# First stage of an attention and expert-routing kernel: x issued ahead of the constants, lambda moved later, transposes placed between projections, squares moved to ScalarE

## The diff under test

Sync issues the first four x tiles, then the nine constants, then the other x tiles. GpSimd clears s_zero first, waits until tiles 2 and 3 of x have landed, and then issues the three weight loads of head 0. Lambda is cut in pieces that stand inside VectorE's pair loop (sums after the statistics of pair 1, difference in pair 2, copy in pair 3), with its exponential on ScalarE behind the first two applies. TensorE transposes tiles 0 to 3, makes lambda's matmul, and then one tile's transposes (tile i + 4) ahead of each projection group i, with the bounds after every second group from the fourth on. The eight squares of k and q are ScalarE activations instead of VectorE multiplications, and ScalarE's order is eviction, apply, eviction, square. VectorE takes the maxima inside the pair loop where it can.

```diff
--- before.py
+++ after.py
@@ -248,11 +248,13 @@
     PRO = [(c, k, m) for c in range(4) for k in range(2) for m in range(2)] + [(0, 2, 0), (0, 2, 1)]
 
     def pro_sync(y):
+        for i in range(4):
+            y.dma_start(s_xs[i][:], xre[i]).then_inc(x_ld[i // 2], 16)
         for dst, src in [(s_identf, identf), (s_identb, identb), (s_ones, onesb), (s_j, jc),
                          (s_lq[0], lq1), (s_lq[1], lk1), (s_lq[2], lq2), (s_lq[3], lk2)]:
             y.dma_start(dst[:], src[:]).then_inc(c_ld, 16)
         y.dma_start(s_rmsc[:], rmss[:]).then_inc(c_ld, 16)
-        for i in range(NT):
+        for i in range(4, NT):
             if i >= 14:
                 y.wait_ge(n_xn, i - 13)
             y.dma_start(s_xs[i % 14][:], xre[i]).then_inc(x_ld[i // 2], 16)
@@ -262,29 +264,15 @@
                         s_zero[:]).then_inc(z_st, 16)
 
     def pro_gpsimd(g):
+        g.memset(s_zero[:], 0.0).then_inc(z_set, 1)
+        g.wait_ge(x_ld[1], 32)
         for k, w in enumerate([wk, wq, wv]):
             g.dma_start(s_w[k][:], w.ap()[0]).then_inc(w_ld[k], 16)
-        g.memset(s_zero[:], 0.0).then_inc(z_set, 1)
 
     def pro_vector(v):
         v.memset(s_eps[:], EPS)
         v.memset(s_r1b[:], SUM_EXP * math.log(2.0))
         v.memset(s_onf[:], 1.0)
-        v.wait_ge(c_ld, 16 * 9)
-        v.tensor_mul(s_lt[0][:], s_lq[0][:], s_lq[1][:])
-        v.tensor_mul(s_lt[1][:], s_lq[2][:], s_lq[3][:])
-        v.drain()
-        v.reduce_sum(s_l[:, 0:1], s_lt[0][:], AX.X)
-        v.reduce_sum(s_l[:, 1:2], s_lt[1][:], AX.X).then_inc(lam_v, 1)
-        v.tensor_scalar_mul(s_rmsc[:], s_rmsc[:], 1.0 - LAM_INIT)
-        v.wait_ge(lam_s, 1)
-        v.tensor_sub(s_l[:, 0:1], s_l[:, 0:1], s_l[:, 1:2])
-        v.drain()
-        v.tensor_scalar_add(s_l[:, 0:1], s_l[:, 0:1], LAM_INIT)
-        v.drain()
-        v.tensor_scalar(s_ld[:], s_identf[0:H, 0:H], s_l[:, 0:1], None, ALU.mult).then_inc(lam_v, 1)
-        v.wait_ge(lam_t, 1)
-        v.tensor_copy(s_lam[:], pS[1][:, 0:H])
         for P in range(8):
             v.wait_ge(x_ld[P], 32)
             if P >= 2:
@@ -299,26 +287,48 @@
                 v.bn_aggr(mv[:, 2 * u:2 * u + 2], bn[:, u * 12:u * 12 + 12])
             v.drain()
             v.tensor_scalar_add(rs[:], mv[:, 1:4:2], EPS).then_inc(n_var, 1)
+            if P == 1:
+                lam_sums(v)
             if P >= 1:
                 pro_shift(v, P - 1)
             if P >= 2:
                 pro_evict(v, 2 * P - 4)
                 pro_evict(v, 2 * P - 3)
+            if P == 2:
+                lam_diff(v)
+            if P == 3:
+                v.wait_ge(lam_t, 1)
+                v.tensor_copy(s_lam[:], pS[1][:, 0:H]).then_inc(lam_v, 1)
+            if P >= 6:
+                pro_max(v, P - 6)
         pro_shift(v, 7)
-        for i in range(12, 16):
-            pro_evict(v, i)
-
-        for i in range(8):
-            c, k = divmod(i, 2)
-            v.wait_ge(p_ev, 4 * c + 2 * k + 2)
-            src = s_k[0][:, c * 1024:(c + 1) * 1024] if k == 0 else s_q[:, c * 1024:(c + 1) * 1024]
-            v.tensor_mul(s_psq[i][:], src, src).then_inc(sq2, 1)
-            if i >= 2:
-                pro_max(v, i - 2)
-        pro_max(v, 6)
-        pro_max(v, 7)
+        pro_evict(v, 12)
+        pro_evict(v, 13)
+        pro_max(v, 2)
+        pro_evict(v, 14)
+        pro_evict(v, 15)
+
+        for i in range(3, 8):
+            pro_max(v, i)
         bound_product(v, 0)
         bound_bias(v, 0)
+
+    def lam_sums(v):
+        v.wait_ge(c_ld, 16 * 9)
+        v.tensor_mul(s_lt[0][:], s_lq[0][:], s_lq[1][:])
+        v.tensor_mul(s_lt[1][:], s_lq[2][:], s_lq[3][:])
+        v.drain()
+        v.reduce_sum(s_l[:, 0:1], s_lt[0][:], AX.X)
+        v.reduce_sum(s_l[:, 1:2], s_lt[1][:], AX.X).then_inc(lam_v, 1)
+        v.tensor_scalar_mul(s_rmsc[:], s_rmsc[:], 1.0 - LAM_INIT)
+
+    def lam_diff(v):
+        v.wait_ge(lam_s, 1)
+        v.tensor_sub(s_l[:, 0:1], s_l[:, 0:1], s_l[:, 1:2])
+        v.drain()
+        v.tensor_scalar_add(s_l[:, 0:1], s_l[:, 0:1], LAM_INIT)
+        v.drain()
+        v.tensor_scalar(s_ld[:], s_identf[0:H, 0:H], s_l[:, 0:1], None, ALU.mult).then_inc(lam_v, 1)
 
     def pro_shift(v, P):
         v.wait_ge(n_rstd, P + 1)
@@ -357,21 +367,29 @@
         s.activation(s_prod[:], s_prod[:], AF.Exp, scale=0.5).then_inc(b_root, 1)
 
     def pro_scalar(s):
+        pro_apply(s, 0)
+        pro_apply(s, 1)
         s.wait_ge(lam_v, 1)
         s.activation(s_l[:], s_l[:], AF.Exp).then_inc(lam_s, 1)
-        for P in range(4):
-            pro_apply(s, P)
-        for i in range(4):
-            pro_proj_evict(s, i)
-        for P in range(4, 6):
-            pro_apply(s, P)
-        for i in range(4, 8):
-            pro_proj_evict(s, i)
-        for P in range(6, 8):
-            pro_apply(s, P)
+        pro_apply(s, 2)
+        pro_apply(s, 3)
+        for k in range(4):
+            pro_proj_evict(s, 2 * k)
+            pro_apply(s, 4 + k)
+            pro_proj_evict(s, 2 * k + 1)
+            pro_square(s, k)
         for i in range(8, 18):
             pro_proj_evict(s, i)
+            if i in (9, 11, 13, 15):
+                pro_square(s, i // 2)
         bound_root(s, 0)
+
+    def pro_square(s, i):
+
+        c, k = divmod(i, 2)
+        s.wait_ge(p_ev, 2 * i + 2)
+        src = s_k[0][:, c * 1024:(c + 1) * 1024] if k == 0 else s_q[:, c * 1024:(c + 1) * 1024]
+        s.activation(s_psq[i][:], src, AF.Square).then_inc(sq2, 1)
 
     def pro_apply(s, P):
         rs, nb = s_rs[P % 2], s_nb[P % 2]
@@ -399,30 +417,38 @@
         s.activation(dst, ring4[i % 4], AF.Copy).then_inc(p_ev, 1)
 
     def pro_tensor(t):
+
         t.wait_ge(c_ld, 16 * 9)
+        for i in range(4):
+            pro_transposes(t, i)
         t.wait_ge(lam_v, 2)
         t.matmul(pS[1][:, 0:H], s_onf[:], s_ld[:], start=True, stop=True).then_inc(lam_t, 1)
-        for c in range(4):
-            for i in range(4 * c, 4 * c + 4):
-                t.wait_ge(n_xn, i + 1)
-                if i >= 2:
-                    t.wait_ge(x_ev, i - 1)
-                for j in range(ND):
-                    tr = t.transpose(pSb[i % 2][:, j * 128:(j + 1) * 128],
-                                     s_xn[i % 4][:, j * 128:(j + 1) * 128], s_identb[:])
-                tr.then_inc(x_tr, 1)
-            t.wait_ge(x_ev, 4 * c + 4)
-            for i in range(4 * c, 4 * c + 4):
-                pro_proj(t, i)
-        for i in range(6):
-            pro_bound(t, i)
+        for i in range(16):
+            if i < 12:
+                pro_transposes(t, i + 4)
+            if i % 4 == 0:
+                t.wait_ge(x_ev, i + 4)
+            pro_proj(t, i)
+            if i >= 3 and i % 2 == 1 and i < 15:
+                pro_bound(t, i // 2 - 1)
+        pro_bound(t, 6)
         pro_proj(t, 16)
         pro_proj(t, 17)
-        pro_bound(t, 6)
         pro_bound(t, 7)
+
+    def pro_transposes(t, i):
+        t.wait_ge(n_xn, i + 1)
+        if i >= 2:
+            t.wait_ge(x_ev, i - 1)
+        for j in range(ND):
+            tr = t.transpose(pSb[i % 2][:, j * 128:(j + 1) * 128], s_xn[i % 4][:, j * 128:(j + 1) * 128],
+                             s_identb[:])
+        tr.then_inc(x_tr, 1)
 
     def pro_bound(t, i):
         t.wait_ge(sq2, i + 1)
+        if i == 0:
+            t.wait_ge(lam_v, 3)
         if i >= 2:
             t.wait_ge(b_max, i - 1)
         bank = pS[1][:, (i % 2) * 512:(i % 2 + 1) * 512]
```

## The computation

```python
x = x + layernorm(attn(layernorm(x), Wq, Wk, Wv, Wo, lambda_q1, lambda_k1, lambda_q2, lambda_k2, rms_scale))
x = x + layernorm(ffn(layernorm(x), router_w1, router_w2, w1, w2, w3))

# attn: 8 heads, differential attention, head size 2 x 128
Q, K, V = X @ Wq.T, X @ Wk.T, X @ Wv.T      # per head: Q1,Q2 / K1,K2 of 128, V of 256
lam = exp(sum(lambda_q1 * lambda_k1)) - exp(sum(lambda_q2 * lambda_k2)) + LAMBDA_INIT   # one per head
attn = softmax(Q1 K1^T / sqrt(128)) - lam * softmax(Q2 K2^T / sqrt(128))
O = attn @ V;  O = O / rms(O) * rms_scale * (1 - LAMBDA_INIT);  out = O @ Wo.T
# ffn: 16 experts, each takes its top 256 of 2048 tokens; silu(x w1) * (x w2) @ w3, weighted, scattered back
```

## The kernel as it stood

| what | us |
|---|---|
| median of 3 runs (lowest to highest) | 2591.18 (2585.86 to 2601.71) |
| profiled execution, its time | 2582.85 |
| its span (slowest core, core 0) | 2581.3 |
| spans of the 8 cores | 2551.7 to 2581.3 |
| mean granted TensorE clock, all cores | 0.883 to 0.888 |
| core 0, 0 to 40 us: PE, VectorE and ScalarE busy | 4.61, 15.67, 7.64 |
| core 0, 40 to 100 us: PE, VectorE and ScalarE busy | 46.58, 28.84, 24.16 |
| core 0, 0 to 110 us: moved by DMA | 19.62 MB, engines busy to about 63 us |

### Its profile

How to read it: one execution, slowest core, us unless ns; L and a number is a source line. 1 busy time by engine, 2 the same in 40 slices (tenths; PEclk the granted TensorE clock), 3 DMA queues, 4 the chain that set the end, 5 groups by cost and what they waited for, 6 DMA issues and landing times.

```text
span 2581.3 us, 32506 instructions; the slowest of 8 cores (2551.7 to 2581.3 us)
## 1 busy us (share of the span) xinstructions
PE 1910.4 (74%) x10930; PEld 1084.8 (42%) x10930; DVE 1296.3 (50%) x1752; ACT 1026.3 (40%) x1304; POOL 236.1 (9%) x329
## 2 busy tenths in 40 slices
PE   3888878798888888876861626867778777787870
PEld 1434334343434343332320325645555555555650
DVE  4476777777777777777640543212222122222217
ACT  3567767787777767776210200101101001010114
POOL 0000000000000000010000101202112111111100
PEclk9989989999999989898986757988988889988995
DMA  9499999999999999999999786999999999999967
GB/s 287 50 115 115 115 109 119 109 113 113 116 110 116 111 109 119 107 119 137 129 136 122 151 140 157 237 250 240 251 247 233 240 247 232 235 245 248 249 157 271
DMA packets 63951, 432.78 MB, mean 168 GB/s; under 512 B 11184, under 2 KB 11600, under 8 KB 34160
## 3 DMA queue, kind: packets, MB, share of 16 engines
q0 software_dynamic: 29600, 243.70, 71.8%
q1 hardware_dynamic: 34192, 187.01, 23.0%
HBM read 611.10 MB, written 170.07 MB: 303 GB/s over the span
## 4 chain that ended last, share of the span: by engine, by line
PE 33%; DMA 19%; DVEq 18%; DVE 15%; another core or an unknown queue 7%; issue 5%; ACT 2%; ACTq 1%; SPq 0%; POOL 0%; POOLq 0%
DMA s_ring<-d_cpy 11%; DVEq L725 10%; PE pS L1286 9%; DMA s_cbc<-d_cnt 7%; DVEq L763 5%; DVE s_acc L726 5%; PE pY L1305 4%; PE pS L470 3%; PE pO L504 3%; PE pM L551 3%; PE pO L530 3%; DVE s_e L764 2%; PE pS L852 1%; ACT s_ln L662 1%
## 5 line engine op out<-in xcount | busy, mean ns | idle before, releaser
L619 ACT ACTIVATE s_e<-pS,s_bias 128x1024 bf16<-128x1024 f32 x512 | 566.7, 1114 | 242.4 <-PE pS L470 240.6
L1286 PE MATMUL pS<-s_xgT,s_ring 128*128 128x256 bf16 x4096 | 507.7, 285 | 125.9 <-DMA s_ring<-d_cpy 124.8
L1286 PEld LDWEIGHTS pS<-s_xgT,s_ring 128*128 128x128 bf16 x4096 | 413.9, 102 | 222.6 <-issue 140.4
L1316 ACT ACTIVATE s_gs<-pS 128x512 bf16<-128x512 f32 x128 | 76.4, 597 | 745.4 <-PE pS L1286 734.0
L1349 DVE TENSOR_TENSOR s_h<-pS,s_gs 128x512 bf16<-128x512 f32 x128 | 87.7, 691 | 500.1 <-PE pS L1286 490.4
L530 PE MATMUL pO<-s_e,s_v 128*128 128x512 bf16 x1024 | 300.7, 400 | 47.1 <-DVE s_e L764 46.6
L726 DVE TENSOR_TENSOR s_acc<-s_acc,s_e 128x1024 f32<-128x1024 f32 x256 | 313.7, 1225 | 23.2 <-ACT s_e L619 1.3
L470 PE MATMUL pS<-s_q,s_k 128*128 128x512 bf16 x1024 | 316.4, 392 | 8.2 <-ACT s_e L619 6.5
L1305 PE MATMUL pY<-s_ring,s_h 128*128 128x512 bf16 x1024 | 265.0, 406 | 56.5 <-DVE s_h L1349 47.6
L551 PE MATMUL pM<-s_xnT,s_w 128*128 128x512 bf16 x896 | 247.2, 383 | 28.9 <-DVE s_cmax L781 28.1
L530 PEld LDWEIGHTS pO<-s_e,s_v 128*128 128x128 bf16 x1024 | 97.8, 102 | 203.8 <-issue 120.2
(11 more groups left out here) (198 smaller groups left out, 1552.0 us busy)
## 6 DMA issues: line engine op xcount, KB each, us to landing
d_cpy<-w POOLq DMA_DIRECT2D x126, 1024.0 KB, 35.7
s_ring<-d_cpy SPq DMA_DIRECT2D x126, 1024.0 KB, 47.9
s_ring<-w POOLq DMA_DIRECT2D x66, 1024.0 KB, 19.0
s_xs<-x SPq DMA_DIRECT2D x16, 512.0 KB, 17.3
d_acc<-s_zero SPq DMA_DIRECT2D x8, 1024.0 KB, 22.6
s_xr<-x SPq DMA_DIRECT2D x16, 512.0 KB, 34.3
s_cbc<-d_cnt SPq DMA_DIRECT2D x16, 512.0 KB
s_fa<-d_acc SPq DMA_DIRECT2D x16, 512.0 KB, 6.8
```

Source lines behind the costliest of these rows:

```text
L619: s.activation(s_e[:, (n % NE) * 1024:(n % NE + 1) * 1024], pS[n % 2][:], AF.Exp, bias=s_bias[h % 2][:], scale=SCALING).then_inc(ex, 1)
L1286: mm = t.matmul(pS[i % 2][:, m * 512 + u * 256:m * 512 + (u + 1) * 256], w[:, (f0 + u) * 1024 + j * 128:(f0 + u) * 1024 + (j + 1) * 128], ...
```

## A guess before measuring

The norm chain (first scores at 77 us) and TensorE alone (74 to 76) bound the first stage; hindering made it 80, about 25 us shorter. Passing on 22 to 23 of the 2591 median gave 2568 us, range 2552 to 2586.

## Timing with the edit

Run time went down by 0.72%.

The changed kernel takes 2576.32 us by its median, against 2595.95 us for the kernel before on the same chips (20 runs each). The ratio is 0.9928 with a 95% interval of 0.9908 to 0.9948, that is 18.7 us less (24 to 13.5) of 2595.95.

What follows compares the result with a forecast made beforehand.

Steps and rivals of the forecast that it cites:

- the front: Start of the first stage: with x loaded first, the first normalised pair comes near 16 us, winning 11 to 12 us.
- the head of before: Old kernel's start: nothing ran until constants landed at 17.1 us; lambda's chain then held the first statistics until 21.35.
- The danger of weights landing late: First-stage loads: weights landing last would put first projection near 60, scores near 107, time about 2595 us; slower 0.03.
- The norm chain's period of 5.98 us: First-stage statistics, shift, apply repeat every 5.98 us: pair 7 at 58, tile 15 transposed near 61.5, scores at 77.
- TensorE's 74 to 76 us alone: First-stage projections, transposes, bounds, V and one cold start, from about 30 us, put first scores at 74 to 76.
- the two limits: First stage: the norm chain (scores at 77) and TensorE's own work (74 to 76) run side by side.
- one cold start of 3 us: First stage: a single restart of TensorE at half rate, counted as 3 us in TensorE's own sum.
- the term for hindering: First stage: norm chain and TensorE delay each other and ScalarE gets 8 squares, so scores at 80 instead of 77.
- Squares on ScalarE: First stage: ScalarE gets 8 squares, named among the reasons for taking 80 us, with no separate size.
- The later stages pass the gain on, but for a little: After the first stage: unchanged stages pass on 22 to 23 of about 25 us, less a little for TensorE's clock.

## Review

### Why the prediction was right in its sum of the front and short in the second half

The main cause of the 18.7 us is that the first stage ends 19.7 us earlier (first scores at 84.7 instead of 104.4 us), and that has two halves. One is the front: with it alone, TensorE in its old order, the scores started at 93.0 (11.4 us less) and the kernel took 0.9957 of the time before. The other is TensorE's new order, with one tile's transposes ahead of each projection group and the bounds, with their squares and maxima, between the groups: with it alone, behind the old front, the scores started at 93.7 (10.7 us less). They sum to 22.1 and overlap by 2.4. The traces show where the second half lies: 7.0 of the 10.7 us are in the stretch from the end of the sixteenth projection group to the scores, which took 12.3 us while six bounds stood in it, in turn with squares and maxima on VectorE, and 5.3 without them; the first projection itself came 1.0 us later, and the stretch of the sixteen groups was 4.7 us shorter, which is what the interleaved transposes gave after the new waits ahead of the bounds. No run moved the bounds alone, so this split is read from the traces and not from an experiment.

**The front, forecast as 11 to 12 us: right in size, in part by luck.** The first normalised pair was forecast near 16 us and came at 16.56 in the slowest core; alone, the front gave 11.4 us. But the forecast put the head of before down to the constants and then lambda's chain (17.1 to 21.35 us), and the weights only as a risk of the change. The runs show another cause. Lambda's place by itself was worth nothing: with lambda in the pair loop and the loads in their old order the first projection stood at 42.5 us, against 42.1 with lambda in front, as x tiles 0 and 1 landed only at 19.04. And x in front with the weights issued at once gave a first projection at 39.4; the wait of GpSimd, which issues the weights when tiles 2 and 3 are there, brought it to 31.3. So, in this order of steps, 8.1 of the 10.8 us from 42.1 to 31.3 are the weights' standing back, and 2.7 x in front together with lambda's place. No run held the weights back with the constants in front, so what each is worth without the other stays open. The mechanism is in the time of the constants' landing: 23.78 us with the weights at once (VectorE waited 4.36 us for them, and the first pair was applied at 25.03), no wait at 15.31 with the weights behind. In the first 17 us the queue of x and the constants got 49.2% of the DMA engines' time and moved 2.15 MB with the weights on the way (35.1%), and 82.8% and 4.16 MB with the weights issued at 12.35 only. The Trainium skill, page "DMA: Bandwidth & Descriptors", section "Queues, rings and completion order", says that each DMA engine takes turns, packet by packet, between the queues that have work for it; by that rule a load of another queue takes its turns from x and the constants, and the traces agree (the constants 8 us or more later).

**The danger of weights landing late, forecast as the strongest way to a slower kernel: it did not come.** In core 1 the weights of k were issued at 12.35 us and took 10.6 us to land, so they were there at about 23 us, ahead of the first projection at 31; those of q, issued at 13.0, took 14.7 us (27.7), ahead of their first use at 37.7.

**The norm chain's period of 5.98 us and TensorE's 74 to 76 us alone: right up to pair 5, then broken, and this is the step that failed.** The forecast had pair 7 applied at 58, tile 15 transposed near 61.5 and the scores at 77 by the norm chain, at 74 to 76 by TensorE alone, let the two limits hinder each other by 3 us (80), and named the squares without a place for their waits in TensorE's order. In the slowest core of the changed kernel pair 5 was applied 30.42 us behind pair 0, against 29.9 forecast. Then TensorE, which had its fourth projection group done at 41.4, stood 4.06 us, until 45.44, for the first square, since in program order the bound stands ahead of the next transposes and on ScalarE the square stands behind an apply. In the ten microseconds from 40 us the granted clock was 0.70, and the next projection group took 3.62 us instead of 1.89. The next tile's transposes came later by that much, VectorE stood 3.25 us for their eviction, which in its order is ahead of the next statistics, and so pair 6 was applied at 55.87 us, 8.89 behind pair 5 instead of 5.98. It happened again at 60.12 (2.37 us, then 3.58 us for a group). Pair 7 was applied at 61.14, but tile 15, behind three more groups in TensorE's order, was transposed only at 69.19; from there to the scores it took 15.4 us, as forecast (15.5). The two waits (6.4) and what the two slowed groups took beyond their 1.73 us each (3.3) are 9.8 us of TensorE's 53.1 from first projection to scores, where the forecast had one cold start of 3 us.

With every bound but the last two moved two groups later, pairs 4, 5 and 6 came 5.79 us apart, the scores started at 77.8 and the time was 0.9905 of that before. So the term for hindering, put at 3 us (77 to 80), was 7.7 (77 to 84.7), and 6.9 of it went with the bounds later. A group's matmuls started 0.426 us apart behind the wait (3.41 / 8 on the chain) and 0.216 else (1.73 / 8): the two levels of TensorE's clock, 1.2 and 2.4 GHz. The Trainium skill, page "TensorE: Matmul & The Clock Gate", section "What's actually happening", names just these two states, idle and busy; the trace agrees.

**Squares on ScalarE, forecast as a small burden: no difference up to the scores.** With them back on VectorE the scores started at 85.0 against 84.7 and the ratio to before was 0.9924 against 0.9928.

**The later stages pass the gain on, but for a little: about right, with the reason only half known.** Of 19.7 us at the first scores, 15.1 were left at the last ones (1222.1 and 1207.0, medians of the cores). The attention stage, whose code is the same, took 1117.7 us before and 1117.4 with the front alone, but 1122.3 in the changed kernel and 1121.5 with the order alone (differences of the medians). The loss lies in single blocks. Here is block 14 of core 1 in the kernel before and then in the changed kernel, twenty microseconds of it and the sum (the first number of the sum is the block's length); PEclk is the third number from the end of a stretch's line:

```profile
607.00:617.00 10.00, 5.83 (x26) 2.20 (x24) 9.52 (x9) 6.92 (x9) 0.49 (x1) 0.89 1.01 109
617.00:627.00 10.00, 8.41 (x33) 3.52 (x34) 7.78 (x9) 4.40 (x5) 0.49 (x1) 0.77 0.96 108
...
sum 37.57, PE 31.16 PEld 13.00 DVE 27.68 ACT 27.12 POOL 1.97; mean PE 7.79 PEld 3.25 DVE 6.92 ACT 6.78 POOL 0.49
```

```profile
589.00:599.00 10.00, 6.20 (x27) 2.34 (x27) 9.37 (x8) 7.30 (x9) 0.49 (x1) 1.00 1.01 112
599.00:609.00 10.00, 7.68 (x23) 2.90 (x24) 7.72 (x9) 3.44 (x4) 0.49 (x1) 0.66 0.95 102
...
sum 39.02, PE 32.27 PEld 13.19 DVE 27.67 ACT 27.30 POOL 1.97; mean PE 8.07 PEld 3.30 DVE 6.92 ACT 6.82 POOL 0.49
```

VectorE is busy 27.68 and 27.67 us. In both kernels TensorE waits 5.7 us for VectorE in this block, and the low stretch of its clock is as long in both (0.89 and 0.77 before, 1.00 and 0.66 in the changed kernel); it only lies elsewhere. Read microsecond by microsecond, in the kernel before it ran from 614.8 to 621.6 us, and TensorE went back to work at 618.59, so it worked 3.0 us at half clock; in the changed kernel it ran from 600.3 to 607.2 with work from 601.32 on, so 5.8 us. Half of the 2.8 us more is 1.4, and the block took 39.02 us instead of 37.57. Which start of the stage leads to which pattern was not settled. The records do show what goes with it: in the three kernels with the squares of the first stage on VectorE (before, front alone, squares back) the stage took 1117.1 to 1118.8 us in 22 of 24 cores and 1121.3 and 1121.7 in two, and in the five with them on ScalarE 1120.0 us or more in all 40. Why is not shown; these squares are no part of that stage. The rest of the program spread by 20 us and more from core to core in every trace, so nothing smaller is read from it; the measured 18.7 us (13.5 to 24) fit both 19.7 and 15.1.

### What to carry to other kernels

At the head of a kernel, order the loads by who is waited for first, over all queues: here three weight loads of another engine's queue, not needed for 20 us more, cost 8.1 us of the first projection until they waited for the first x tiles, while moving a short chain of small instructions out of the way gave nothing by itself as the data behind it was not there. When transposes and matmuls are interleaved on TensorE, ask of each instruction with a wait of its own (here a bound that needs a square) what stands behind it: it held up the transposes, their evictions and the statistics of the next pair, and was worth 6.9 us of the stage when it was moved two groups later, with no instruction added or taken away. Ask too what stands between the last big group and the next stage's first instruction: six bounds there, in turn with squares and maxima on another engine, go with 7.0 us of the stage. And moving work to another engine is worth what the chain shows, not its busy time: eight squares moved between VectorE and ScalarE for no difference at the end of their stage.

### What was not expected of the hardware

Nine constants of 146 KB in all, issued behind 2 MB of x, were waited for until 23.78 us when the three weight loads were issued at 2.8 us by GpSimd, and were there at 15.31 us when those were issued at 12.86 (slowest core). The attention stage, the same instructions in every kernel here, took 1117.1 to 1118.8 us or 1120.0 to 1124.7 us. Its first blocks differ from core to core (35.77 to 36.93 us for the first full one before), yet from the tenth on all eight cores agree within 0.1 us, in the kernel before and again in the changed one. In the block that was looked into, the difference lies in how much of a low stretch of TensorE's granted clock falls into its wait, where it costs nothing, and how much behind it (3.0 or 5.8 us).
